# Spreading the smallest distances of each head through DRAM instead of by products with unit rows, with new engine orders

**Profile.** The page is one execution under the profiler, slowest core; times in us unless marked ns, Lnnn a source line. Parts: engine busy times, 40 slices in busy tenths (PEclk is TensorE's granted clock), DMA queues, the critical chain, the costliest instruction groups (busy, mean ns, idle before and its releaser), DMA issues.

```text
span 1059.3 us, 24503 instructions
## 1 busy us (share of the span) xinstructions
PE 972.9 (92%) x8539; PEld 781.0 (74%) x8539; DVE 762.6 (72%) x1698; ACT 730.5 (69%) x1201; POOL 83.9 (8%) x92
## 2 busy tenths in 40 slices
PE   7778899999999999999999999999999999987644
PEld 4557687878788787878787887878787878765423
DVE  5344767869696878878696978788786969675552
ACT  1143586777969686877879696868778696957470
POOL 3000100000101010000001010100000010100000
PEclk8799999999999999999999999999999999998876
DMA  3730402122222104022222222040222221100200
GB/s 86 179 60 3 68 6 43 40 31 49 31 44 35 31 24 56 20 38 43 31 49 31 42 35 33 20 59 21 33 47 31 49 31 38 30 6 10 32 11 10
DMA packets 45866, 40.67 MB, mean 38 GB/s; under 512 B 6642, under 2 KB 45580, under 8 KB 45836
## 3 DMA queue, kind: packets, MB, share of 16 engines
q1 hardware_dynamic: 45836, 40.28, 21.5%
HBM read 10.28 MB, written 4.11 MB: 14 GB/s over the span
## 4 chain that ended last, share of the span: by engine, by line
PE 59%; DVE 16%; ACT 12%; issue 8%; DMA 2%; SPq 1%; DVEq 0%; ACTq 0%
PE bank L994 11%; PE bank L782 8%; PE bank L819 7%; PE bank L791 4%; PE pair L915 4%; PE bank L800 3%; ACT gpr L723 3%; PE bank L1004 3%; DVE g_ext L1181 3%; PE bank L971 2%; ACT fpr L700 2%; PE pair L956 2%; PE pair L903 2%; PE pair L936 2%; ACT gpr L720 2%
## 5 line engine op out<-in xcount | busy, mean ns | idle before, releaser
L1193 DVE SCALAR_TENSOR_TENSOR gpr<-gpr,bank 128x1004 f32<-128x1004 f32 x128 | 152.0, 1198 | 55.7 <-PE bank L945 42.0
L1181 DVE TENSOR_REDUCE g_ext<-pair 128x4 f32<-128x1004 f32 x128 | 152.8, 1195 | 13.1 <-PE pair L915 12.7
L723 ACT ACTIVATE gpr<-gpr 128x1004 f32<-128x1004 f32 x128 | 130.0, 1046 | 7.0 <-DVE gpr L1193 7.0
L717 ACT ACTIVATE gpr<-pair 128x1004 f32<-128x1004 f32 x128 | 129.4, 1011 | 7.6 <-PE pair L956 7.1
L720 ACT ACTIVATE gpr<-gpr 128x1004 f32<-128x1004 f32 x128 | 133.6, 1044 | 0.6
L994 PE MATMUL bank<-f_yt,w 128*128 128x251 f32 x512 | 123.8, 385 | 1.2 <-ACT h L745 0.7
L700 ACT ACTIVATE fpr<-pair 96x760 f32<-96x760 f32 x128 | 99.1, 800 | 8.5 <-PE pair L939 7.5
L994 PEld LDWEIGHTS bank<-f_yt,w 128*128 128x128 f32 x512 | 93.4, 192 | 10.7 <-ACT h L745 0.9
L745 ACT ACTIVATE h<-bank,col 128x251 fp8e4<-128x251 f32 x128 | 53.1, 467 | 56.7 <-PE bank L994 56.7
L915 PE MATMUL pair<-g_K,g_Q 128*128 128x251 f16 x512 | 75.6, 274 | 11.5 <-DVE g_ext L1181 6.4
L956 PE MATMUL pair<-g_Q,g_K 128*128 128x251 f16 x512 | 77.7, 275 | 4.5 <-ACT gpr L717 3.3
(11 more groups left out here) (212 smaller groups left out, 2177.9 us busy)
## 6 DMA issues: line engine op xcount, KB each, us to landing
f_Q<-f_qh SPq DMA_DIRECT2D x32, 128.0 KB, 3.4
f_K<-f_kh SPq DMA_DIRECT2D x32, 128.0 KB, 3.8
g_Q<-g_qh SPq DMA_DIRECT2D x32, 128.0 KB, 3.5
g_K<-g_kh SPq DMA_DIRECT2D x32, 128.0 KB, 4.8
xs<-in_x SPq DMA_DIRECT2D x16, 128.0 KB
f_Q<-f_ql SPq DMA_DIRECT2D x16, 128.0 KB, 4.3
f_K<-f_kl SPq DMA_DIRECT2D x16, 128.0 KB, 4.4
g_Q<-g_ql SPq DMA_DIRECT2D x16, 128.0 KB, 5.4
```

The costliest lines, as they stand in the source:

```text
L717: ac.activation(slots, sco.bank(stage)[:, :, 0:2 * T], ACT.Ln).then_inc(g_log.sem, 1)
L723: ac.activation(slots, slots, ACT.Exp, scale=-1.0).then_inc(sg.pr.sem, 1)
L1181: ve.tensor_reduce(g.ext[:, :, 2 * n2:2 * n2 + 2].rearrange("p k j -> p j k"), sco.bank(stage)[:, :, 0:2 * T].rearrange("p h (k t) -> p h ...
L1193: ve.scalar_tensor_tensor(t, t, CLOSEST, shift[:, None, 0:2 * T].to_broadcast([P, 2, 2 * T]), ALU.max, ALU.subtract).then_inc(g_shift.sem, 1)
```

**Old kernel.**

- median of three runs: 1059.04 us (1056.91 to 1059.04)
- profiled execution, its own time: 1061.19 us
- span of the profiled execution: 1059.3 us
- TensorE busy (matmul): 972.9 us, 92%
- VectorE busy: 762.6 us, 72%
- ScalarE busy: 730.5 us, 69%
- transfers: 40.67 MB, 21.5% of 16 engines' span

**Task.**

```python
q2 = jnp.sum(q * q, axis=-1)
k2 = jnp.sum(k * k, axis=-1)
qk = jnp.einsum('bhid,bhjd->bhij', q, k)
d2 = jnp.maximum(q2[..., :, None] + k2[..., None, :] - 2.0 * qk, 1e-12)
attn = jax.nn.softmax(-jnp.sqrt(d2), axis=-1)
out = jnp.einsum('bhij,bhjd->bhid', attn, v)
```

**Change tried.** The products g_c and their unit rows are gone. The row tile of 16 heads x 251 queries in 16-bit floats is written to a scratch tensor in DRAM, and from there two transfers, of eight heads each, read it to all 128 partitions (nearb); VectorE's subtraction reads nearb instead of a bank. The orders of all engines are new: the stages g_m and g_near of ScalarE, and g_d0 to g_d3 of VectorE, stand one turn earlier than before, TensorE's g_b4 too, and several stages of the first layer have moved across the turn's edge. The new orders of the engines are shown in full, the old ones are left out but for two lines.

```diff
     "sync": [("tok_x", 0), ("f_m", 1), ("g_q", 2), ("g_k", 2), ("g_ql", 2), ("g_kl", 2), ("g_sq", 2),
-             ("f_q", 0), ("f_k", 0), ("f_ql", 0), ("f_kl", 0), ("out", 3)],
-    "gpsimd": [("g_p", 2), ("g_r", 2), ("f_r", 0)],
...
+             ("f_q", 0), ("f_k", 0), ("f_ql", 0), ("f_kl", 0), ("g_near", 2), ("g_nb", 2), ("out", 3)],
+    "gpsimd": [("f_r", 1), ("g_p", 2), ("g_r", 2)],
...
+               ("f_q", 0), ("g_b0", 2), ("g_o", 3), ("f_u", 1), ("f_k", 0), ("g_b1", 2), ("g_d0", 2), ("g_t2", 3),
+               ("g_b2", 2), ("f_o", 1), ("g_b3", 2), ("g_d1", 2), ("g_b4", 2), ("g_m", 2), ("f_t2", 1),
+               ("g_near", 2), ("route", 3), ("g_d2", 2), ("ff_a0", 1)],
+    "tensor": [("f_a2", 1), ("f_a3", 1), ("ff_a2", 2), ("f_a4", 1), ("f_a5", 1), ("ff_a3", 2), ("g_b5", 3),
+               ("f_m", 1), ("ff_b", 2), ("f_w", 1), ("f_b0", 1), ("f_b1", 1), ("tok_s", 0), ("g_b6", 3),
+               ("g_t", 2), ("g_v0", 3), ("f_b2", 1), ("g_q", 2), ("f_b3", 1), ("g_k", 2), ("g_b7", 3),
+               ("tok_h", 0), ("f_v0", 1), ("g_w", 2), ("f_b4", 1), ("f_b5", 1), ("g_sq", 2), ("g_v1", 3),
+               ("f_b6", 1), ("f_b7", 1), ("g_n0", 3), ("g_n1", 3), ("f_v1", 1), ("g_a0", 2), ("g_a1", 2),
+               ("f_t", 0), ("g_u", 3), ("f_n0", 1), ("f_n1", 1), ("g_a2", 2), ("g_a3", 2), ("g_o", 3), ("f_q", 0),
+               ("g_b0", 2), ("g_a4", 2), ("f_u", 1), ("f_k", 0), ("g_b1", 2), ("g_a5", 2), ("f_o", 1),
+               ("g_t2", 3), ("g_b2", 2), ("g_a6", 2), ("g_b3", 2), ("moe0", 3), ("g_a7", 2), ("g_b4", 2),
+               ("moe1", 3), ("f_t2", 1), ("f_a0", 0), ("f_a1", 0), ("g_near", 2), ("ff_a0", 1), ("count", 3),
+               ("ff_a1", 1)],
+    "vector": [("g_y", 2), ("g_d4", 3), ("f_w", 1), ("g_d5", 3), ("g_q", 2), ("g_k", 2), ("g_d6", 3), ("g_d7", 3),
+               ("g_sq", 2), ("tok_h", 0), ("g_w", 2), ("g_n0", 3), ("f_y", 0), ("g_n1", 3), ("g_a0", 2),
+               ("g_a1", 2), ("f_n0", 1), ("g_a2", 2), ("g_a3", 2), ("f_n1", 1), ("g_o", 3), ("g_a4", 2),
+               ("f_q", 0), ("g_z", 3), ("g_a5", 2), ("f_k", 0), ("f_o", 1), ("g_a6", 2), ("f_z", 1), ("g_a7", 2),
+               ("g_m", 2), ("moe0", 3), ("moe1", 3), ("route", 3), ("f_a0", 0), ("f_a1", 0), ("count", 3),
+               ("f_a2", 0), ("f_a3", 0), ("g_d0", 2), ("f_a4", 0), ("f_a5", 0), ("g_d1", 2), ("g_d2", 2),
+               ("ff_b", 1), ("g_s", 1), ("g_d3", 2)],
 }
...
         near = sb("near", [P, 2, NH])
-        near16 = sb("near16", [P, TP], F16)
-        head_row = sb("head_row", [P, NH, P], F16)
+        near16 = sb("near16", [NH, T], F16)
+        nearb = sb("nearb", [P, NH, T], F16)
...
+        near_d = nc.dram_tensor("near_scratch", (NH, T), F16, kind="Internal").ap()
...
+        g_nd = signal("g_near_out", 1, 16)
+        g_nb = [signal(f"g_near_in{n}", 1, 16) for n in range(2)]
...
+                if stage == "g_near":
+                    sp.wait_ge(g_n16.sem, g_n16.at(b))
+                    settled(sp)
+                    for part in g_nb:
+                        sp.wait_ge(part.sem, part.before(b))
+                        settled(sp)
+                    sp.dma_start(near_d, near16[:, :]).then_inc(g_nd.sem, 16)
+                if stage == "g_nb":
+                    sp.wait_ge(g_nd.sem, g_nd.at(b))
+                    settled(sp)
+                    sp.wait_ge(g_shift.sem, g_shift.before(b))
+                    settled(sp)
+                    for n in range(2):
+                        sp.dma_start(nearb[:, n * NH // 2:(n + 1) * NH // 2, :],
+                                     bass.AP(near_d.tensor, n * NH // 2 * T, [[0, P], [T, NH // 2], [1, T]])).then_inc(g_nb[n].sem, 16)
...
                 if stage == "g_near":
-                    await_read(ac, "g_c7", b)
+                    ac.wait_ge(g_nd.sem, g_nd.before(b))
                     await_result(ac, stage, b)
-                    ac.activation(near16[0:NH, :], gen.bank(stage)[0:NH, 0:TP], ACT.Copy).then_inc(g_n16.sem, 1)
+                    ac.activation(near16[:, :], gen.bank(stage)[0:NH, 0:T], ACT.Copy).then_inc(g_n16.sem, 1)
...
-                    mm.then_inc(result(stage)[0].sem, 1)
-                if stage.startswith("g_c"):
-                    pe.wait_ge(g_n16.sem, g_n16.at(b))
-                    bank_free(gen, turn, stage, it)
-                    for k in range(2):
-                        mm = pe.matmul(gen.bank(stage)[:, k * T:(k + 1) * T], head_row[:, 2 * int(stage[3:]) + k, :], near16[:, 0:T],
-                                       start=True, stop=True)
                     mm.then_inc(result(stage)[0].sem, 1)
...
                 if stage.startswith("g_d"):
                     n2 = int(stage[3:])
-                    await_result(ve, f"g_c{n2}", b)
+                    ve.wait_ge(g_nb[n2 // 4].sem, g_nb[n2 // 4].at(b))
                     ve.wait_ge(g_dist.sem, g_dist.at(b, n2 + 1))
                     t = gpr[:, 2 * n2 % NPG:2 * n2 % NPG + 2, :]
-                    shift = gen.bank(f"g_c{n2}")
-                    ve.scalar_tensor_tensor(t, t, CLOSEST, shift[:, None, 0:2 * T].to_broadcast([P, 2, 2 * T]),
+                    shift = nearb[:, 2 * n2:2 * n2 + 2, :].rearrange("p h t -> p (h t)")
+                    ve.scalar_tensor_tensor(t, t, CLOSEST, shift[:, None, :].to_broadcast([P, 2, 2 * T]),
                                             ALU.max, ALU.subtract).then_inc(g_shift.sem, 1)
```

More of the change, by code:

```diff
@@ L73 @@
     "sync": [("tok_x", 0), ("f_m", 1), ("g_q", 2), ("g_k", 2), ("g_ql", 2), ("g_kl", 2), ("g_sq", 2),
-             ("f_q", 0), ("f_k", 0), ("f_ql", 0), ("f_kl", 0), ("out", 3)],
-    "gpsimd": [("g_p", 2), ("g_r", 2), ("f_r", 0)],
[6 rows of a table removed]
-               ("g_v1", 3), ("f_b7", 1), ("f_t", 0), ("f_v1", 1), ("g_u", 3), ("f_q", 0), ("g_o", 3), ("f_u", 1),
[14 rows of a table removed]
-               ("f_a5", 1), ("ff_b", 2), ("g_s", 2), ("f_w", 1), ("g_y", 2), ("g_d3", 3), ("g_d4", 3),
-               ("g_d5", 3), ("g_q", 2), ("g_k", 2), ("tok_h", 0), ("g_d6", 3), ("g_d7", 3), ("g_sq", 2),
[3 rows of a table removed]
-               ("moe1", 3), ("g_m", 2), ("route", 3), ("f_a0", 0), ("count", 3)],
+             ("f_q", 0), ("f_k", 0), ("f_ql", 0), ("f_kl", 0), ("g_near", 2), ("g_nb", 2), ("out", 3)],
+    "gpsimd": [("f_r", 1), ("g_p", 2), ("g_r", 2)],
[10 rows of a table added]
+               ("f_m", 1), ("ff_b", 2), ("f_w", 1), ("f_b0", 1), ("f_b1", 1), ("tok_s", 0), ("g_b6", 3),
[8 rows of a table added]
+    "vector": [("g_y", 2), ("g_d4", 3), ("f_w", 1), ("g_d5", 3), ("g_q", 2), ("g_k", 2), ("g_d6", 3), ("g_d7", 3),
[5 more added lines that the diff above has]
+               ("ff_b", 1), ("g_s", 1), ("g_d3", 2)],
 }
@@ L121 @@
            "ff_a2", "ff_a3", "ff_b", "g_t", "g_q", "g_k", "g_w", "g_sq", "g_near", "g_n0", "g_n1", "g_u", "g_o", "g_t2",
-           "moe0", "moe1", "count", *(f"g_c{n}" for n in range(8))]
+           "moe0", "moe1", "count"]
 SCORES = [*(f"f_a{n}" for n in range(6)), *(f"f_b{n}" for n in range(8)),
@@ L128, in family @@
 def family(stage):
-    return stage.rstrip("0123456789") if stage in SCORES + VALUES or stage[0:3] == "g_c" or stage[0:4] == "ff_a" or stage[0:3] == "moe" else stage
+    return stage.rstrip("0123456789") if stage in SCORES + VALUES or stage[0:4] == "ff_a" or stage[0:3] == "moe" else stage
 class Count:
@@ L366, in build @@
             "f_t2": (sf.yt2, 1), "g_t2": (sg.yt2, 1), "ff_b": (f_h2b, 1), "g_sq": (g_nl, 1),
-            "moe0": (m_z, 2), "moe1": (m_z, 4), "count": (m_r, 11), **{f"g_c{n}": (g_shift, n + 1) for n in range(8)},
+            "moe0": (m_z, 2), "moe1": (m_z, 4), "count": (m_r, 11),
             **{f"ff_a{k}": (f_hid, 2 * k + 2) for k in range(4)},
@@ L376, in build @@
         val.readers = {f"{h}_v{n}": (s.pv, n + 1) for h, s in (("f", sf), ("g", sg)) for n in range(2)}
-        SMALL = 24
+        SMALL = 21
         settles = sem("settles")
@@ L555, in settle @@
                 po.wait_ge(made, n)
-            for t in (zeros, ident, sorted_ident, mask_q, mask_k, heads_of, lead, epsc, near16, head_row):
+            for t in (zeros, ident, sorted_ident, mask_q, mask_k, heads_of, lead, epsc):
                 step(po.memset(t[:], EPS if t is epsc else 0.0))
@@ L572, in _ @@
                                   pattern=[[1, P]], channel_multiplier=-1))
-            step(po.affine_select(out=head_row[:], in_=head_row[:], compare_op=ALU.not_equal, fill=1.0, base=0,
-                                  pattern=[[-1, NH], [0, P]], channel_multiplier=1))
             step(po.iota(iota_e[:], pattern=[[0, 2], [-1, NE]], base=NE, channel_multiplier=0))
```

**After the run.** Slower: a run takes 1.7% more time than it did.

The changed kernel takes 1076.46 us (median; 1072.11 to 1076.85) against 1057.97 us for the kernel before on the same chip: 1.0166 of its time, 95% interval 1.0148 to 1.0184 (the two medians alone give 1.0175). It is slower, by under 2% but clear of the noise; the forecast was 1020 us.

What follows compares the result with a forecast made beforehand. The prediction took TensorE to bound the kernel where the change acts. From 1059 us it took 42 for the removed products and added 4 for the round trip and a fuller VectorE, giving about 1020 us, range 1007 to 1038.

Steps and rivals of the forecast that it cites:

- TensorE's time comes off the total nearly one for one: In steady stretches TensorE, busy 98.2 to 98.5 us of every 100, bounds the kernel; time taken from it leaves the total.
- some twenty per cent to spare: In the same steady stretches, VectorE and ScalarE were said to have some twenty per cent of their time free.
- The saving of 39 to 48.6 us: 256 unit-row products leave TensorE's stream: 44 us taken, 41 to 42 counted because the last turns gain little.
- The price of 150 to 190 ns: Busy time per TensorE product: 190 ns for unit-row products in twos, 152 ns for distance products in fours.
- the change adds about 4 us in all: Charge of 0.2 to 0.3 us in each of 16 turns for the visible round trip and a fuller VectorE.
- a fuller VectorE: Extra load on VectorE, charged together with the visible round trip within the 4 us; not sized separately.
- the round trip is just about hidden: DRAM store and read back, about 10 us, covered by about ten TensorE stages, some 13 us.
- The rival that put half of the round trip into each turn: Half of the 10 us stops TensorE in each of 16 turns: 80 us against 42 saved, 1097 us; slower had chance 0.05.

**Why the prediction was wrong.**

The change took sixteen unit-row products out of each of sixteen turns of TensorE, and spread their rows through DRAM instead. The forecast was 1020 us; the kernel takes 1076.5 us against 1058. What made it slower is mainly a collision of VectorE and GpSimd that the change brings about, 11.7 of the 18.5 us; what kept the gain from showing are new waits of TensorE for ScalarE and VectorE.

- **That TensorE's time comes off the total nearly one for one, if nothing new makes it wait: this failed, and it is where the gain went.** The condition did not hold. In a steady turn TensorE's work fell from 57.5 to 56.3 us, but its idle time rose from 0.9 to 3.3 us. With the collision made harmless (the squares of the keys cut to a few columns) it was still idle for 2.85 us, and the turn was 59.1 us against 58.4; the longest of its waits there are 0.8 us for the roots of ScalarE, 0.7 us for a result of VectorE and 0.5 us for ScalarE's activation in the feed-forward. The averages of 79% that the forecast called "some twenty per cent to spare" hide that ScalarE is busy for 23.6 of the 24 us after the second feed-forward product starts, and VectorE for 27.2 of the last 29.2 us of a turn. With the products alone taken out of the old kernel, it took 1062.3 us against 1057.3, and a turn 58.6 us against 58.4; but that run also made two feed-forward stages share a bank, a wait of 0.6 us a turn, so it does not show how much of the relief the full stretches alone swallow. With three exponentials of ScalarE halved, a turn without the products took 57.85 us and one with them 58.29: in these orders the limits lie within about half a microsecond of each other. Which part of the new orders causes which wait stays open.
- **The saving of 39 to 48.6 us: mis-sized, apart from that.** The price of 150 to 190 ns was busy time over count, in which the start of each short group is counted that overlaps with its neighbours. The chain of waits before shows what a pair takes in a full stream:

```profile
511.90 1.73 PE bank L782 x8
513.63 0.21 PE bank L945 x2
513.85 0.11 PE pair L936
```

  0.21 us for two, 8 x 0.21 us = 1.7 us a turn, 27 us in sixteen turns; TensorE's busy time fell by 972.9 - 947.3 = 25.6 us. The Trainium skill (Perfetto Trace Analysis, Identifying the Most-Contended Engine) says that the busy share of matmuls misleads about headroom because they are pipelined, and looks at the share of weight loads. The trace fits that: weight loads were busy 74% of the span, next to 72% for VectorE and 69% for ScalarE, no engine far ahead of the others.
- **That the change adds about 4 us in all: the step that was missing.** The forecast counted the wait for the load and "a fuller VectorE", and did not ask what the subtraction's new source does. It now reads both inputs from SBUF, and in the new orders it runs beside GpSimd's squares of the keys in each steady turn, which read SBUF too. The eighth subtraction ends up at 2.16 us for 1.20, the squares at 1.96 and 1.88 us for 1.16 and 1.04, on the chain that sets the turn. With the squares cut to a few columns, all else as changed, the kernel took 1064.8 us against 1076.5; the same cut in the old kernel, where squares and subtractions do not meet in a steady turn, gave 1056.98 against 1057.25 us, so the squares' own length costs nothing. That it is the operand's place shows in the old orders: where a subtraction overlaps the squares by 0.9 us in one of the last turns, it takes 1.20 us with the operand in PSUM and, with the products left out and the operand in SBUF, 2.05 us. This collision is the main cause of the slowdown: 11.7 of 18.5 us. Of the 1.2 us that a steady turn grew it is 0.5 us, some 6 us over the run; another 3.8 us came back in the last two turns together. The other 0.7 us of the steady turn stay without the collision and are not explained further. The Trainium skill (SBUF — State Buffer, Who interferes with whom) says that a VectorE instruction with two SBUF inputs contends with a GpSimd instruction that reads SBUF, and that one then waits for the other. The trace agrees: 518.71 to 521.98 us for two subtractions, with the squares in between.
- **That the round trip is just about hidden, for 4 us: right, with two sizes off that made up for each other.** Without the store and the loads the kernel took 1073.2 us, 3.3 us less. The steady turn did not move (59.56 against 59.60 us). The store and the two loads took some 7 us from the first issue to the last landing, not 10, and TensorE's stages that were to cover them some 9.5 us, not 13. The rival that put half of the round trip into each turn, at 1097 us, was wrong.
- **The sum.** The forecast is 56 us short. Some 15 us of that is the size of the saving (42 credited, 27 by spacing) and 11.7 us the collision; some 30 us remain, and the new idle time of TensorE with the collision made harmless, about 2.0 us in each of sixteen turns, comes to as much. This last is an estimate from one steady turn. The old orders without the products took 1062.3 us, the changed kernel with the squares cut short 1064.8 us and the whole one 1076.5 us; the new orders were not run with the products, so what they are worth alone stays open.

**What to carry to other kernels.**

An engine that is 98% busy need not be the only limit when the others are full in stretches: cut the turn into pieces and read each engine's share in each, before crediting work that is taken off one of them. When stages leave a fixed order, look at which of those left now share a bank, and what filled the time between them. Price a short instruction in a full stream by the time from its start to the next one's, not by busy time over count. When an operand of VectorE moves from PSUM to SBUF, look at what GpSimd does in the same microseconds of the new order.

**What the runs showed of the hardware.**

Where VectorE's subtraction read SBUF alone, it and GpSimd's squares went one after the other rather than at half speed. The squares' first instruction starts at 518.95 us while a subtraction is under way and takes 0.8 us longer than in the kernel before; that subtraction takes its usual 1.19 us, the next 1.0 us more than usual, and the squares' second instruction 0.8 us more. With squares of 8 columns it is GpSimd alone that waits: two subtractions took 2.31 us together, as without company, and the squares 1.01 and 1.04 us, though they took 0.20 us each in the old kernel with nothing in their way. With the operand in PSUM a subtraction (1.20 us) and the squares (1.04 us) overlapped for 0.9 us and neither grew. In each of these meetings it was the later starter that waited. A shorter overlap with another GpSimd sum (f_hb) made one more subtraction in each steady turn of the changed kernel up to 1.38 us long.
